# Attention on one core: ones-matmuls and weighted values in separate places of TensorE's step

## The edit

Each step of TensorE is now: two pairs, `sums` of two steps before it, two pairs, `pv` of two steps before it. So `sums` moves from behind the fourth pair to behind the second, and from one step back to two. In the first octet of a unit, where `ps_o` is handed over, the pieces are regrouped to fit, and one `sums` more stands behind the last step. The numbers of instructions and their sizes are unchanged.

```diff
--- before.py
+++ after.py
@@ -592,6 +592,43 @@
                 pe.sem_inc(passed["pe"], 1)
                 pe.transpose(ps_a[turn_bank()][:, :].bitcast(BF16)[0:SPLITS * QB, 0:P], m_part[:, :, :].rearrange("p s b -> p (s b)"), ident_b[:, :]).then_inc(n_turned, 1)
 
+            def products(hs, hm, c, o, j, half):
+                for part in range(2):
+                    if hm is not None:
+                        bank_free(hm, c, o, 2 * j + half, part)
+                    scores(hs, c, o, j, half, part)
+                    if hm is not None:
+                        maxima(hm, c, o, 2 * j + half, part)
+
+            def between(u, n, j, first, starts):
+
+                if not first:
+                    sums(n if j >= 2 else n - 1, (j - 2) % OCT)
+                elif j < 2:
+                    if not starts:
+                        sums(n - 1, OCT - 2 + j)
+                elif j == 3:
+                    if not starts:
+
+                        pe.wait_ge(pv_copied, u)
+                    pv(n, 0, True, False)
+                    sums(n, 0)
+                elif j > 3:
+                    sums(n, j - 2)
+
+            def behind(u, n, j, first, starts):
+
+                if not first:
+                    pv(n if j >= 2 else n - 1, (j - 2) % OCT, False, False)
+                elif j < 2:
+                    if not starts:
+                        pv(n - 1, OCT - 2 + j, False, j == 1)
+                elif j == 3:
+                    pv(n, 1, False, False)
+                    sums(n, 1)
+                elif j > 3:
+                    pv(n, j - 2, False, False)
+
             def octet(hs, hm, c, o, first):
                 u = unit(hs, c)
                 n = u * NOCT + o
@@ -609,43 +646,15 @@
                     if first and j == TURN_AT + 1 and not last(hs, c):
 
                         pe.wait_ge(n_copied, u + 2)
-                    for i in range(4):
-                        if hm is not None:
-                            bank_free(hm, c, o, 2 * j + i // 2, i % 2)
-                        scores(hs, c, o, j, i // 2, i % 2)
-                        if hm is not None:
-                            maxima(hm, c, o, 2 * j + i // 2, i % 2)
+                    products(hs, hm, c, o, j, 0)
+                    between(u, n, j, first, start(hs, c))
+                    products(hs, hm, c, o, j, 1)
                     if first and j == TURN_AT and not last(hs, c):
                         if hm is not None:
 
                             pe.wait_ge(a_reduced, unit(hm, c) * BLOCKS + last_in_bank(4 * (TURN_AT + 1)) + 1 + BANKS)
                         turn_maxima(*after(hs, c))
-                    if not first:
-                        sums(n if j else n - 1, (j - 1) % OCT)
-                        pv(n if j >= 2 else n - 1, (j - 2) % OCT, False, False)
-                    elif j < 2:
-                        if not start(hs, c):
-                            if j == 0:
-                                sums(n - 1, OCT - 1)
-                            pv(n - 1, OCT - 2 + j, False, j == 1)
-                    elif j == 3:
-                        if not start(hs, c):
-
-                            pe.wait_ge(pv_copied, u)
-                        pv(n, 0, True, False)
-                        pv(n, 1, False, False)
-                        sums(n, 0)
-                    elif j == 4:
-                        sums(n, 1)
-                        sums(n, 2)
-                        pv(n, 2, False, False)
-                    elif j == 5:
-                        sums(n, 3)
-                        sums(n, 4)
-                        pv(n, 3, False, False)
-                    elif j > 5:
-                        sums(n, j - 1)
-                        pv(n, j - 2, False, False)
+                    behind(u, n, j, first, start(hs, c))
 
             pe.wait_ge(prepared, 7)
             pe.sem_inc(s_ready, 2)
@@ -663,6 +672,7 @@
                     pe.wait_ge(n_copied, 1)
             over(pe, octet)
             end = UNITS * NOCT - 1
+            sums(end, OCT - 2)
             sums(end, OCT - 1)
             pv(end, OCT - 2, False, False)
             pv(end, OCT - 1, False, True)
```

## The computation

```python
def xattn(x, cond, ...):                  # x: 4096 tokens, cond: 8192 tokens, 16 heads of 16
    q = fq_sym(heads(x @ Wq + bq) / 4)    # 8-bit integers times a scale per token and head
    k, v = fq_sym(heads(cond @ Wkv + bkv))
    attn = softmax(einsum('bhqd,bhkd->bhqk', q, k))
    s = max(attn over k) / 255
    attn = clip(round(attn / s), 0, 255) * s
    return einsum('bhqk,bhkd->bhqd', attn, v) @ Wp + bp
x = x + xattn(layernorm(x), ctx_2048, ...)
x = x + recurrent_block(layernorm(x))     # conv, gates, scan
x = x + experts(layernorm(x))             # 8 experts, top 2
```

## Baseline

| what | value |
|---|---|
| time, median of 3 runs (lowest, highest) | 8662.71 us (8655.22, 8664.67) |
| profiled execution, its own time | 8666.99 us |
| its span in the trace | 8665.3 us |
| TensorE (matmul) busy | 6787.5 us, 78% |
| VectorE busy | 6000.7 us, 69% |
| ScalarE busy | 5056.8 us, 58% |
| GpSimd busy | 4019.0 us, 46% |

### One profiled run, no edit

How to read it: one execution, slowest core, us unless ns; L and a number is a source line. 1 busy time by engine, 2 the same in 40 slices (tenths; PEclk the granted TensorE clock), 3 DMA queues, 4 the chain that set the end, 5 groups by cost and what they waited for, 6 DMA issues and landing times. The chain is left out here.

```text
span 8665.3 us, 172634 instructions
## 1 busy us (share of the span) xinstructions
PE 6787.5 (78%) x46660; PEld 2054.0 (24%) x46660; DVE 6000.7 (69%) x9927; ACT 5056.8 (58%) x5034; POOL 4019.0 (46%) x2497
## 2 busy tenths in 40 slices
PE   6772988888888888888888888888888895666666
PEld 4330112222222222222222222222222222333333
DVE  4336998888888888888888888888888602333334
ACT  3341037777777777777777777777677783223222
POOL 0110036666666666666666666666666671000000
PEclk6675579999999999999999999999999997767777
DMA  1221000001000000100000010000000001000000
GB/s 55 70 75 35 2 9 10 13 10 15 13 9 13 9 13 9 15 13 9 13 9 13 9 15 13 9 13 9 13 9 11 9 9 45 10 19 11 10 10 5
DMA packets 570252, 142.98 MB, mean 17 GB/s; under 512 B 437910, under 2 KB 559385, under 8 KB 569242
## 3 DMA queue, kind: packets, MB, share of 16 engines
q1 hardware_dynamic: 570138, 141.87, 8.6%
HBM read 85.35 MB, written 44.04 MB: 15 GB/s over the span
## 5 line engine op out<-in xcount | busy, mean ns | idle before, releaser
L753 DVE TENSOR_REDUCE mx<-ps_a 128x512 f32 (+1 forms) x8192 | 5073.2, 684 | 901.7 <-PE ps_a L555 894.9
L697 ACT ACTIVATE y<-ps_s,scale 128x1024 f32<-128x1024 f32 x4096 | 4344.6, 1111 | 1632.2 <-PE ps_s L563 1617.2
L742 POOL TENSOR_SCALAR p_int<-y 128x2048 f16<-128x2048 f32 x2048 | 3893.1, 1901 | 2201.3 <-PE ps_o L581 1395.1
L563 PE MATMUL ps_s<-q_op,k_sum 54*128 54x512 bf16 x8192 | 2540.9, 385 | 944.0 <-DVE mx L753 845.6
L555 PE MATMUL ps_a<-k_max,q_op 48*128 (+1 forms) x8192 | 2689.5, 397 | 130.3 <-DMA q_op<-q_parts_dram 110.9
L572 PE MATMUL ps_o<-y,ones_z 128*32 128x512 f32 x16384 | 2187.9, 609 | 0.4 <-ACT y L697 0.4
L563 PEld LDWEIGHTS ps_s<-q_op,k_sum 54*128 54x128 bf16 x8192 | 624.3, 93 | 3393.1 <-DVE mx L753 1680.4
L581 PE MATMUL ps_o<-p_int,v_tile 128*32 128x512 f16 x8192 | 817.3, 382 | 0.9 <-POOL p_int L742 0.9
L555 PEld LDWEIGHTS ps_a<-k_max,q_op 48*128 48x128 bf16 x8192 | 644.8, 94 | 386.2 <-issue 371.3
L572 PEld LDWEIGHTS ps_o<-y,ones_z 128*32 128x32 f32 x16384 | 333.1, 108 | 511.9 <-issue 490.0
L581 PEld LDWEIGHTS ps_o<-p_int,v_tile 128*32 128x32 f16 x8192 | 236.5, 97 | 608.4 <-issue 561.8
(11 more groups left out here) (241 smaller groups left out, 3196.6 us busy)
## 6 DMA issues: line engine op xcount, KB each, us to landing
k_sum<-k_sum_dram SPq DMA_DIRECT2D x512, 54.0 KB
k_parts_dram<-k_parts_t SPq DMA_DIRECT2D x96, 128.0 KB
k_sum_dram<-k_parts_t SPq DMA_DIRECT2D x192, 64.0 KB
k_max<-k_parts_dram SPq DMA_DIRECT2D x48, 256.0 KB, 6.2
q_op<-q_parts_dram SPq DMA_DIRECT2D x192, 64.0 KB, 2.2
v_tile<-v_int SPq DMA_DIRECT2D x512, 20.0 KB, 2.1
q_parts_dram<-q_parts_t SPq DMA_DIRECT2D x64, 128.0 KB, 1.9
k_x<-ctx SPq DMA_DIRECT2D x32, 256.0 KB, 2.7
```

Source lines behind the costliest of these rows:

```text
L563: mm = pe.matmul(ps_s[:, half, part * 512:(part + 1) * 512], k_sum[SR, j // GRP, j % GRP * P:(j % GRP + 1) * P], q_op[SR, c, n * 512:(n + ...
L697: act.activation(y[:, j, half * (QC // 2):(half + 1) * (QC // 2)], ps_s[:, half, :], ACT.Exp, scale=scale[:, j // GRP, j % GRP:j % GRP + 1 ...
L742: pool.tensor_scalar(p_int[:, j % 4, :], y[:, j, :], 255.0, HALF, ALU.mult, ALU.add).then_inc(rounded, 1)
L753: vec.tensor_reduce(mx[:, qb, bass.ds(o * 2 + kh, 1)], ps_a[(qb * 2 + kh) % BANKS][:, :], AX.X, ALU.max).then_inc(a_reduced, 1)
```

## On the chip

The edit saved 3.3% of the run time.

| what | value |
|---|---|
| time after, median (lowest, highest) | 8371.61 us (8367.2, 8380.94) |
| time before, beside it | 8661.95 us (8655.22, 8664.67) |
| ratio, 95% interval | 0.9667 (0.9651 to 0.9684) |
| span of the profiled execution | 8379.2 us |

Faster by 290 us, where 590 us were forecast and 8270 us was the upper end of the range.

What follows compares the result with a forecast made beforehand. The prediction took VectorE to set the pace in attention, with ScalarE close behind. Saving 0.31 us in each of 1,920 steps, about 590 us, gave 8663 - 590 = 8073 us; it predicted 8075 us, between 7960 and 8270 us.

Steps and rivals of the forecast that it cites:

- The distance over the ones-matmuls: TensorE's time from pair to pair across the ones-matmuls after the cut: about 0.32 + 0.89 = 1.21 us.
- boundaries of octets and units included: Attention stage: about 2.6 us a step where 2.95 stood, boundaries included; 0.31 us less in each of 1,920 steps.
- the loops: Per attention step: VectorE's four reductions, 2.48 us, and ScalarE's loop, about 2.5 us; expected step about 2.6 us.
- The other side: Ones-matmuls between the halves delay ScalarE, which sets a step above 2.95 us, say 3.0; about 8760 us; slower 0.07.

## Afterwards

### Why the prediction was right in its mechanism and wrong in its size

**What made the kernel faster.** The prediction held that one long block of TensorE work behind the fourth pair starves VectorE of a filled `ps_a` bank for 0.34 us in every step, and that cutting the block in two removes this. That the block is the cause is shown. With the block put back together behind the fourth pair, and nothing else changed, the kernel takes 8681.95 us beside 8678.43 us before (ratio 1.0007, interval 0.9998 to 1.0017), and the 0.34 us stand in each step again. With the cut the ratio is 0.9667, or 290 us less.

**A part that the prediction passed over.** The ones-matmuls also moved to a step later. With the cut alone, working on the step just before, the kernel takes 8694.29 us (1.0020): they wait for ScalarE, and the bubble comes back as 0.32 us. The later step alone is worth nothing, and the cut alone is worth nothing; together they give the gain.

**The distance over the ones-matmuls.** Forecast 1.21 us from pair to pair, measured 1.31: behind the ones-matmuls the next pair starts after 0.99 us, not 0.89. The regular step came to 2.61 us. The prediction had about 2.6 us, but as the average with all boundaries in it, and summed with 0.31 us less than 2.95, which is 2.64. The measured average is 2.81 us.

**The step that failed: "boundaries of octets and units included".** This term was a guess added on top of the loops, and no row stood behind it. Forecast were 0.31 x 64 = 19.8 us for each of the 30 units (an octet is eight steps, a unit eight octets, a head two units). In the middle of the stage a unit gained 9.4 us. The missing 10.4 us, with each part given for the average of a head's two units:

- **The long step at an octet's start, 4.8 us.** In 13 of a head's 16 octets, that is in all but octet 0 of both units and octet 1 of the first, the first step takes 3.35 instead of 2.61 us: 13 x 0.74 / 2. The cause is in the code: 32 blocks do not divide by three banks, so the first two blocks of an octet have one reduction less of slack. Before, this waited unseen, because a new octet's first pair came behind the long block, which outlasted the wait. Once the block was cut, the short weighted values stood there (0.33 us). In one kernel with the banks taken in turn, the step at a start that goes on in turn is 2.59 us, and at a start that goes back to bank 0 it is 3.18 us. That kernel takes 8123.54 us (0.9366). Not all of its gain is the banks': its octets are also written out for TensorE and VectorE, and its regular step is shorter too (2.50 us, every fourth 2.62). With the two pieces exchanged in octets 1 to 7, so that the ones-matmuls stand ahead of an octet's start again, the first step is 2.81 to 2.93 us. The jump of TensorE's loop (3.20 to 3.29 us with the loop written out, 8341.48 us) and the key address (3.20 us with the same keys read in every octet, 8349.28 us) are only small parts.
- **The step before was shorter than 2.95 us, 2.3 us.** In these 13 octets it was 2.88 us on average. The 2.95 us held the first octets and a wait for a key load. So 0.27 us a step were to be had instead of 0.31.
- **Octets 0 and 1 of a head's first unit, 2.8 us.** They were to gain 5.0 us together and took 0.7 us longer. In octet 1 TensorE waits for the load of a key operand, 4.52 us before and 5.52 us after: SyncE's queue needs 17 us in both kernels for the transfers ahead of it. In octet 0 the granted clock fell to 0.50 for a while, and TensorE waited 1.04 us for a copy by ScalarE that 16 ones-matmuls had covered before.
- **Octet 0 of a head's second unit, 0.5 us.** It gained 1.46 us of 2.5. The same copy is waited for.

The first part is shown by runs. The last two are read from the traces, and no run tried how much of them each wait and the clock explain.

**The other side.** That ScalarE's loop would push the step above 2.95 us was given a small chance, and did not happen in the changed kernel: ScalarE was idle 209.0 us in a window of 1000 us, where it had been idle 278.9. With the ones-matmuls and the weighted values in each other's places in octets 1 to 7, the kernel takes 8260.08 us (0.9526) and the regular step stays at 2.61 us, so the ones-matmuls between the halves do not set it.

**A clock that fell.** In the kernel after, TensorE ran at 0.50 from 4052.5 to 4055 us, that is 1.2 instead of 2.4 GHz, and the ones-matmuls took 1.86 us to the next pair instead of 0.99. It had stood idle for 1.75 us at the start of the head's first unit. In the kernel before it stood idle for 2.65 us at the same place, and the clock stayed at 1.00, so what made it fall stays open. The Trainium skill, "TensorE: Matmul & The Clock Gate", "What's actually happening", says that the throttled clock is the default and that activity releases it. The trace agrees as far as there are two levels and the clock is back at 1.00 from 4055.3 us, after a stretch in which TensorE was busy for 2.50 of 2.50 us.

**Why three banks.** The kernel holds three banks of `ps_a`, four of `ps_s` and one of `ps_o`. The Trainium skill, "PSUM — Partial Sum Buffer", "Specifications (TRN2)", gives eight banks to a partition, so a fourth bank for maxima is not to be had here; no run tried it.

### What to carry to other kernels

Where one engine refills a small ring of buffers for another, what matters is the longest piece of other work between two refills, not the sum: compare it with the time that the ring bridges, and cut it if it is longer. Check that the pieces do not then wait for a third engine. And before a gain per step is multiplied by the number of steps, look at where the pattern breaks: a ring that does not divide the trip count loses one buffer of slack at each restart, and a block that is about to go may be what hides it. Look as well for waits whose end is set elsewhere, such as a load behind a fixed series of transfers in a queue: time saved ahead of such a wait is not gained.

### What the runs showed of the hardware that was not expected

- The regular step was 2.61 us with VectorE's octets in a loop, and 2.50 us (every fourth 2.62) in the kernel with them written out and the banks in turn, at the same mean of 684 ns for a reduction.
- Computing an address in TensorE's queue put 0.16 to 0.19 us between a score product and its partner at an octet's start (4483.49 and 4483.68, 4483.99 and 4484.15 in the kernel after). With the address fixed they start together.
- Behind the f32 ones-matmuls the next pair starts after 0.99 us, the weighted values after 0.89.
